# A four-stage cross-attention and adapter block in fp32: each product of three rounded matmuls becomes one plain fp32 matmul

### What is the reference?

```python
x = x + L0_xattn(layernorm(x), ctx, ...)   # 32 heads of 32, 8 key/value heads, 1024 context rows
x = x + L0_ffn(layernorm(x), ...)          # x @ W_base.T + b, and top 2 of 8 experts of rank 16
x = x + L1_xattn(layernorm(x), ctx, ...)   # 32 heads of 128, 4 key/value heads, keys from ctx and x: 1536
x = x + L1_ffn(layernorm(x), ...)          # top 16 of 64 experts of rank 8

# L1_xattn
hidden_states = jnp.concatenate([context, latents], axis=1)
q = (latents @ Wq).reshape(b, q_len, N_KV_HEADS, N_GROUPS, HEAD_DIM)
k = (hidden_states @ Wk).reshape(b, kv_len, N_KV_HEADS, HEAD_DIM)
v = (hidden_states @ Wv).reshape(b, kv_len, N_KV_HEADS, HEAD_DIM)
scores = jnp.einsum('bqhgd,bkhd->bhgqk', q, k) * scale
attn = jax.nn.softmax(scores.astype(jnp.float32), axis=-1).astype(q.dtype)
out = jnp.einsum('bhgqk,bkhd->bqhgd', attn, v)
return out.reshape(b, q_len, N_HEADS * HEAD_DIM) @ Wo
```

### What was edited?

Three things change.

- A product of three rounded matmuls is one matmul on the fp32 operands. The high and low copies, and the instructions on ACT, POOL and DVE that made them, are gone. The rings of weights are now plain (4 slots, 2 for the query weights of layer 1). Layer 0's packed scores stay in fp32r; its values are one plain fp32 matmul per block of 128 keys for all tiles.
- The context is loaded once per batch and stays in SBUF, as do layer 1's keys and values, which went through DRAM before.
- Batches and head groups are Python loops: the program is written out. In layer 1 the maximum and the exponential work on 512 columns instead of 1536, and the evacuations of the turned exponentials are divided between ACT (one in three) and DVE.

```diff
-            def mm3(o, wh, wl, mh, ml, start, stop, check=True):
-
-                pe.matmul(o, wh, mh, start=start, stop=False, skip_group_check=not check)
-                pe.matmul(o, wh, ml, start=False, stop=False, skip_group_check=not check)
-                return pe.matmul(o, wl, mh, start=False, stop=stop, skip_group_check=not check)
...
-                        pe.wait_ge(g_lo, G(b, w0 + c) + extra)
+                        wait_g(w0 + c)
                         first, last = c == 0, c == n - 1
                         for k in range(8):
                             if first and before is not None:
                                 before(k)
-                            for o, wh, wl, mh, ml, opens, check in chunks[c][1](c, s, k):
-                                mm = mm3(o, wh, wl, mh, ml, first and opens, last, check)
+                            for o, stationary, moving, opens, check in bank(c, slot(w0 + c), k):
+                                mm = pe.matmul(o, stationary, moving, start=first and opens, stop=last, skip_group_check=not check)
...
-                    for i in range(2):
-                        c, m = 2 * u + i, slice(i * T, (i + 1) * T)
-                        if u < UT - 1:
-                            pe.matmul(o, vw[:, g % 2, c, 0:VW], ph0[:, n % RP0, m], start=c == 0, stop=False)
-                            mm = pe.matmul(o, vw[:, g % 2, c, 0:VW], pl0[:, n % RP0, m], start=False, stop=False)
-                        else:
-                            mm = pe.matmul(o, vx[:, g % 2, i, 0:VW], ex[:, j % 2, m], start=False, stop=c == C0 - 1)
+                    for i in range(2):
+                        c = 2 * u + i
+                        mm = pe.matmul(ps[0:VW, OB0[j % 2], :], v0[:, c, q, :], e0[:, n % RE0, i * T:(i + 1) * T], start=c == 0, stop=c == C0 - 1)
                     mm.then_inc(pv0_done, 1)
...
+                    def scores1(j, c):
+
+                        n = j * C1 + c
+                        t, k = c // 3, c % 3
+                        if c == 0:
+                            pe.wait_ge(q_out, head1(b, h, j) + 1)
+                        if n >= SR1:
+                            pe.wait_ge(e_done, chunk1(b, h, j, c) - SR1 + 1)
...
+                        pe.matmul(ps[:, n % SR1, :], q1[:, j % 2, t * P:(t + 1) * P], k1[:, h, k * 512:(k + 1) * 512],
+                                  start=True, stop=True).then_inc(s_ready, 1)
...
                     for j in range(R1):
...
+                        for c in range(C1):
+                            turn1(j, c)
+                            ahead = ahead1(j, c)
+                            if ahead is not None:
+                                scores1(*ahead)
+                            if c < 4 and j + 2 < R1:
+                                q_project(j + 2, [c + 4])
+                            if c >= 8 and j + 3 < R1:
+                                q_project(j + 3, [c - 8])
+                            pending.append((j, c))
+                            while len(pending) > LAG1 or pending[0][0] < j:
+                                pv1(*pending.pop(0))
+                            if c == 6:
+                                spread_inverses(j)
...
-            with pe.Fori(0, B) as b:
...
+            for b in range(B):
+                batch(b)
```

More of the change, by code:

```diff
@@ L155, in block_program @@
+        xf = sb("xf", [P, DC, T], F32)
         with ExitStack() as part:
-            v0h = sb("v0h", [P, C0, KV0 * HD0], F32R, part)
-            v0l = sb("v0l", [P, C0, KV0 * HD0], F32R, part)
-            with ExitStack() as inner:
[L159 to L182, removed]
@@ L183, in block_program @@
-        with ExitStack() as part:
+            cx = sb("cx", [P, DC, S], F32, part)
+            k0h = sb("k0h", [P, 2, S], F32R, part)
+            k0l = sb("k0l", [P, 2, S], F32R, part)
+        e1 = sb("e1", [P, 2 * TT, S1], F32)
+        with ExitStack() as part:
+            kp = sb("kp", [P, 3, S], F32R, part)
+            qp = sb("qp", [P, 2, R0, T], F32R, part)
+            qh = sb("qh", [P, KV0, T], F32R, part)
+            ql = sb("ql", [P, KV0, T], F32R, part)
+            v0 = sb("v0", [P, C0, KV0, VW], F32, part)
+            nmh = sb("nmh", [R0, T], F32R, part)
+            nml = sb("nml", [R0, T], F32R, part)
+            rb0 = sb("rb0", [P, T], F32, part)
+            low0 = sb("low0", [P, 2, T], F32, part)
@@ L184, in block_program @@
+        with ExitStack() as part:
+            k1 = sb("k1", [P, KV1, S1], F32, part)
+            v1 = sb("v1", [P, C1, KV1 * HD1], F32, part)
+            with ExitStack() as inner:
+                eT = sb("eT", [P, RT1, T], F32, inner)
+                q1 = sb("q1", [P, 2, T], F32, inner)
+                rb1 = sb("rb1", [P, T], F32, inner)
+                qw = sb("qw", [P, NQR, DC, P], F32, inner)
             bias_sb = sb("bias_sb", [P, D], F32, part)
@@ L446, in store @@
-                def store(i, acc, dst_h, dst_l):
-                    wait(acc_evac, b * NACC + (acc + 2))
-                    high, low = stage(i)
-                    sp.dma_start(dst_h, high.bitcast(F32)).then_inc(st_done[STAGE[i]], 16)
-                    sp.dma_start(dst_l, low.bitcast(F32)).then_inc(st_done[STAGE[i]], 16)
-                def wait_stores(first, last):
-                    for slot in sorted(set(STAGE[first:last])):
-                        wait(*stored(b, max(i for i in range(first, last) if STAGE[i] == slot)))
@@ L457, in k0_dst @@
-                def k0_dst(part, i):
-                    return k0s[ds(b, 1), part, (i // 2) * P:(i // 2 + 1) * P, (i % 2) * T:(i % 2 + 1) * T].rearrange("a p s -> p (a s)")
-                def k1_dst(part, h, s0):
-                    return k1s[ds(b, 1), part, h, :, s0:s0 + T].rearrange("a p s -> p (a s)")
-                def v1_dst(part, c):
-                    return v1s[ds(b, 1), part, c].rearrange("a p n -> p (a n)")
+                    if c == 0 and b > 0:
+                        wait(t_ready, b * H1 * C1)
@@ new lines, in batch @@
+                    load_ctx(c)
+                    if c == 3:
+                        if b > 0:
+                            for t in range(TT):
+                                wait(ev_dve, (b - 1) * NED + D_ORDER.index(("bw", 2 * t + 1)) + 1)
+                                sp.dma_start(out[b - 1, t * P:(t + 1) * P], x[:, t, :]).then_inc(out_stored, 16)
+                            wait(out_stored, b * TT * 16)
+                        sp.dma_start(x[:, :, :], x_in[b].rearrange("(t p) d -> p t d", p=P)).then_inc(x_landed, 16)
@@ new lines, in pack_k, with pack_q @@
+                def pack_k(q):
+                    for r in range(3):
+                        lo = q % 4 * HD0
+                        sp.dma_start(kp[r * HD0:(r + 1) * HD0, q % 3, :].bitcast(F32),
+                                     (k0h, k0l)[r // 2][lo:lo + HD0, q // 4, :].bitcast(F32)).then_inc(k_packed[q % 3], 16)
+                def pack_q(q, j):
+                    for r in range(3):
+                        sp.dma_start(qp[r * HD0:(r + 1) * HD0, q % 2, j, :].bitcast(F32),
+                                     (qh, ql)[r % 2][j * HD0:(j + 1) * HD0, q, :].bitcast(F32)).then_inc(q_packed[q % 2][j], 16)
@@ new lines, in pack_max, with store_sum @@
+                def pack_max(q):
+                    wait(mx0_done, item0(b, q, 2 * GT) + (2 if q + 1 < KV0 else 1))
+                    for r, row in ((0, nmh), (1, nml)):
+                        sp.dma_start(qp[NK0 + r:NK0 + r + 1, q % 2, :, :].bitcast(F32), row[:, :].bitcast(F32)).then_inc(m_packed[q % 2], 16)
+                def store_sum(q, j):
+                    wait(sum0_out, head0(b, q, j) + 1)
+                    sp.dma_start(sum0s[b:b + 1, q, j * T:(j + 1) * T], low0[HD0:VW, j % 2, :]).then_inc(sum0_stored[j % 2], 16)
@@ new lines, in load_sums, with store_inverses, load_inverses @@
+                def load_sums(q):
+                    wait(sum0_stored[0], sum0_count(b, q, 2))
+                    wait(sum0_stored[1], sum0_count(b, q, 3))
+                    sp.dma_start(sum0[:, :], sum0s[b, q].rearrange("(p n) -> p n", p=P)).then_inc(sum0_landed, 16)
+                def store_inverses(q):
+                    wait(inv0_done, b * KV0 + q + 1)
+                    sp.dma_start(inv0s[b, q].rearrange("(p n) -> p n", p=P), inv0[:, :]).then_inc(inv0_stored, 16)
+                def load_inverses(q):
+                    wait(inv0_stored, (b * KV0 + q + 1) * 16)
+                    if b * KV0 + q > 0:
+                        wait(act0_done, b * KV0 + q)
+                    for j in range(R0):
+                        sp.dma_start(rb0[j * HD0:(j + 1) * HD0, :],
+                                     inv0s[b:b + 1, q, j * T:(j + 1) * T].to_broadcast([HD0, T])).then_inc(rb0_landed, 16)
@@ L531, in _ @@
+                for q in range(4, KV0):
+                    load_g(G_Q0 + q, wq0_tile(q))
                 load_g(G_WO0, rows(wo0, 0))
+                load_g(G_WO0 + 1, rows(wo0, 1))
```

(208 more changed lines are left out.)

1232 lines of the change are left out of this document (392 added, 840 removed).

### What did one profiled run look like?

The page is one execution under the profiler, slowest core; times in us unless marked ns, Lnnn a source line. Parts: engine busy times, 40 slices in busy tenths (PEclk is TensorE's granted clock), DMA queues, the critical chain, the costliest instruction groups (busy, mean ns, idle before and its releaser), DMA issues.

```text
span 3782.0 us, 50720 instructions
## 1 busy us (share of the span) xinstructions
PE 3584.5 (95%) x16896; PEld 2804.7 (74%) x16896; DVE 1948.3 (52%) x2504; ACT 1767.7 (47%) x2487; POOL 1179.2 (31%) x591
## 2 busy tenths in 40 slices
PE   8999999899999999999889999998999999999998
PEld 7666678787787787787676656786877877877876
DVE  5666212455455455455556663124554554554555
ACT  3678522454354454454236785224543544544542
POOL 5688743111111111111256887431111111111112
PEclk9999999999999999999999999999999999999999
DMA  5111334202002002000251113342021020021002
GB/s 176 42 43 29 101 115 137 78 29 68 29 29 67 29 29 67 29 29 28 74 176 44 41 29 101 115 137 78 29 68 29 29 67 29 29 67 29 29 28 73
DMA packets 187100, 231.86 MB, mean 61 GB/s; under 512 B 19728, under 2 KB 128272, under 8 KB 186832
## 3 DMA queue, kind: packets, MB, share of 16 engines
q1 hardware_dynamic: 186832, 228.36, 19.2%
HBM read 181.64 MB, written 33.82 MB: 57 GB/s over the span
## 4 chain that ended last, share of the span: by engine, by line
issue 71%; POOL 27%; PE 1%; POOLq 0%; DVE 0%; ACT 0%; DVEq 0%
POOL pl L1308 10%; POOL gl L1308 9%; POOL qwl L1308 4%; POOL cl L1308 2%; POOL act L1369 0%; PE ps L672 0%; PE ps L673 0%; PE ps L674 0%; POOL x L1395 0%; POOL rstd L1322 0%; POOL vw L1340 0%; POOL kp L1349 0%; POOLq L1311 0%; PE ps L738 0%; POOL vx L1341 0%
## 5 line engine op out<-in xcount | busy, mean ns | idle before, releaser
L1066 ACT ACTIVATE ph<-ps 128x512 fp32r<-128x512 f32 x768 | 457.1, 598 | 811.3 <-PE ps L813 811.3
L1308 POOL TENSOR_TENSOR gl<-graw,gh 128x1024 fp32r<-128x1024 f32 (+1 forms) x204 | 420.7, 2063 | 1177.5 <-ACT gh L1066 1177.5
L1444 DVE TENSOR_TENSOR pl<-ps,ph 128x512 fp32r<-128x512 f32 x768 | 520.9, 685 | 391.3 <-ACT ph L1066 391.3
L1658 DVE TENSOR_REDUCE nmax<-ps 128x1 f32<-128x1536 f32 x256 | 449.8, 1757 | 388.6 <-PE ps L674 388.6
L1308 POOL TENSOR_TENSOR qwl<-qraw,qwh 128x1024 fp32r<-128x1024 f32 x64 | 152.4, 2381 | 1271.6 <-ACT qwh L1066 1271.6
L1066 ACT ACTIVATE gh<-graw 128x1024 fp32r<-128x1024 f32 (+1 forms) x204 | 188.5, 924 | 674.3 <-PE ps L674 632.6
L1308 POOL TENSOR_TENSOR pl<-e,ph 128x1024 fp32r<-128x1024 f32 x192 | 454.2, 2382 | 94.2 <-ACT ph L1150 93.2
L813 PE MATMUL ps<-ident,e 128*128 128x128 f32 x3072 | 457.4, 272 | 5.9 <-ACT e L1237 5.7
L813 PEld LDWEIGHTS ps<-ident,e 128*128 128x128 f32 x3072 | 380.0, 141 | 107.5 <-ACT e L1237 11.2
L1237 ACT ACTIVATE e<-ps,nmax 128x1536 f32<-128x1536 f32 x256 | 394.2, 1540 | 89.6 <-DVE nmax L1658 89.6
L1519 DVE TENSOR_REDUCE half<-ps 128x1 f32<-128x512 f32 x512 | 344.7, 687 | 116.1 <-PE ps L761 113.5
(11 more groups left out here) (179 smaller groups left out, 6477.0 us busy)
## 6 DMA issues: line engine op xcount, KB each, us to landing
graw<-in_wo_dram SPq DMA_DIRECT2D x80, 512.0 KB, 3.3
qraw<-in_wq_dram SPq DMA_DIRECT2D x64, 512.0 KB, 4.1
craw<-in_ctxT_dram SPq DMA_DIRECT2D x32, 512.0 KB, 3.7
graw<-in_w_kv_dram SPq DMA_DIRECT2D x48, 256.0 KB, 2.7
graw<-in_wq_dram SPq DMA_DIRECT2D x16, 512.0 KB, 4.5
qp<-qh SPq DMA_DIRECT2D x128, 64.0 KB, 2.0
graw<-in_wbase_dram SPq DMA_DIRECT2D x16, 512.0 KB, 3.4
graw<-in_w_kv_dram SPq DMA_DIRECT2D x16, 512.0 KB, 3.8
```

What stands on the lines that cost most here:

```text
L1066: return sc.activation(o, i, ACT.Copy, scale=scale)
L1308: return po.tensor_tensor(o, i, h.bitcast(F32), ALU.subtract)
L1444: return v.tensor_tensor(o, i, h.bitcast(F32), ALU.subtract)
L1658: v.tensor_reduce(nmax[:, j % 2, t:t + 1], ps[:, s_bank(j, t):s_bank(j, t) + 3, :].rearrange("p a n -> p (a n)"), X, ALU.max, negate=True) ...
```

### How long did it take before?

| what | value |
|---|---|
| time, median of 3 runs (lowest to highest) | 3782.77 us (3780.81 to 3783.23) |
| the profiled execution's own time, its span | 3783.91 us, 3782.0 us |
| TensorE (PE) busy | 3584.5 us, 95% |
| weight loads (PEld) busy | 2804.7 us, 74% |
| DVE, ACT, POOL busy | 1948.3 us, 1767.7 us, 1179.2 us |
| DMA | 231.86 MB, mean 61 GB/s |
| mean granted TensorE clock | 0.986 |
| ACT's waits in layer 1 for TensorE's transposes (`ph` from `ps`, L813) | 811.3 us |
| PE transposes of layer 1's exponentials (L813) | 3072 |
| DVE row maxima: layer 1 (1536 columns), layer 0 (512 columns) | 256 of 1757 ns, 512 of 687 ns |
| ACT exponentials of layer 1 (1536 columns) | 256 of 1540 ns |

### Did it help?

Run time went up by 16.3%.

| | before | after |
|---|---|---|
| time, median of 4 runs each | 3782.36 us | 4400.06 us |
| ratio, 95% interval | | 1.1634 (1.1613 to 1.1654) |
| the profiled execution's own time, its span | 3783.91 us, 3782.0 us | 4399.62 us, 4397.6 us |
| TensorE busy, and idle (span less busy) | 3584.5 us, 197.5 us | 4336.4 us, 61.2 us |
| mean granted TensorE clock | 0.986 | 0.997 |

A forecast was written before the change was run, and what follows sets the result against it. The prediction took TensorE to bound the kernel: 3783 us plus 770 for longer products and layer 0's values, less 110 idle given back, is 4443. Longer cover for waits made it 4430 us, range 4340 to 4530.

The forecast's parts named there:

- The products: On TensorE, 3584 plain fp32 products of 512 columns cost 0.17 us more each, 610 us; 128 half-width ones add about 10.
- Layer 0's values: In layer 0's attention, 192 tiles go from four rounded passes, 0.93 us, to 1.72: 150 us more.
- What is given back: Removed splits, second context load and DRAM trips cost only where TensorE waits: 110 of 198 us idle return.
- The other side: If a plain fp32 product costs 0.59 us, 3584 save 0.10 each, ending near 3400; chance of faster 0.03.

### Why was the prediction right?

The forecast was 4430 us in a range of 4340 to 4530, and the measured time is 4400.06. Direction, limit and main cause were right; the single terms were mis-sized. That the total is off by only 30 us is in part luck. The longer products raised TensorE's busy time by 574 us where 620 was forecast, layer 0's values cost 207 where 150 was, and what came back was 38 + 127 = 165 where 110 was; the errors of -46, +57 and -55 partly cancel.

**The main cause.** The kernel is bound by TensorE, and on it one plain fp32 matmul of 512 columns costs more than the three rounded ones that it replaces: two records of 0.43 us, 0.86, against three of 0.23, 0.68 to 0.69. With only the three rounded matmuls of each product replaced by one plain one in the kernel before, and all splits kept, the time rose from 3779.66 to 4320.74 us: 541 of the 620 us. With only layer 0's value products put back into rounded passes in the kernel after, the time fell from 4400.06 to 4193.46, so those cost 207 us more. The rest of the change is what lies between these two runs, which have the same number of matmuls of each kind (layer 0's value products are 97 columns wide in one and 33 in the other): it saved 4320.74 - 4193.46 = 127. The three make up the 620 us between the kernels (541 + 207 - 127, each rounded), by the way they are formed. The Trainium skill, "FP8 and Floating Point Precision", section "TensorE Precision Notes", says that true fp32 takes four passes through the array. The trace comes near it in what a product costs, 0.86 us or 3.8 times the 0.227 of one rounded pass (the median step in the products with the output weights), though it shows two records and not four.

**The products were oversized.** The step was 3584 products at 0.17 us, 610 us, and 10 for those of half width. With this replacement alone the time rose by 541. TensorE's busy time rose by 574 and its idle time fell by 38, as longer products cover more of each wait. Of the gap between 620 and 574, up to 18 us are the granted clock, 0.986 before and 0.992 in that run: 3782.0 x 0.014 = 53 us short of full speed before, 4318.4 x 0.008 = 35 in that run. The remaining 28 us aren't settled. In layer 1's attention of the kernel after, three rounded matmuls (all on the same operands) in place of one plain one, for 1536 products, saved 242 us, 0.158 each.

**Layer 0's values were undersized.** The step was 192 tiles from 0.93 to 1.72 us, 150 in all; the run that put the rounded passes back measured 207, 1.08 a tile. The pass count was right, but the sum took each matmul at the step it has among its own kind. These products stand between rounded matmuls, and every stay of TensorE in plain fp32 (a tile's plain products between rounded matmuls) cost 0.31 us more. In the last group of heads, where nothing else interferes, two tiles took 4.69 us with one stay and 5.00 with two. The plain tiles of the kernel before, from which the sum was read, show next to nothing of this (2.20 us where their steps make 2.18): they are 97 columns wide, and the change made them 33.

**What is given back.** The step was that removed splits and transfers are mostly off the path and return 110 us of 198 us idle. All of the rest of the change returned 127, of which 98 were TensorE's idle time (160 us with plain products and splits, 61.6 without splits). The low parts of turned exponentials, context and layer 1's queries held TensorE for 26.3, 25.8 and 14.7 us in the run that kept them. Together with the 38 us that longer products cover by themselves, idle time fell from 198 to 61 us. Busy time fell by 28 us besides: up to 14 are clock (0.992 to 0.995, 35 us short of full speed against 21), and the other 14 no run here takes apart. The 127 also hold a loss: 64 tiles of layer 0's values are plain in both of these runs and became 33 columns wide, an estimate of 64 x 0.31 = 20 us. What writing out the loops did by itself wasn't tried.

**The other side.** The way to 3400 us, one record of 0.59 us for a product, did not come: a product is two records at steps of 0.43.

### What carries over to other kernels?

Where TensorE is busy for 95% of the time, count its passes before counting anything that other engines do: 1124 us less work on POOL and 64 MB less traffic were worth 127 us together with everything else, and one matmul for three cost 541. A high and low split that needs three rounded passes is faster on TensorE than a plain fp32 product (0.69 against 0.86 us here), as long as the splits keep up on the engines beside it. What a matmul costs is the step from start to start in a row of its own kind (0.227 and 0.43 us here, not the recorded 0.39 and 0.59), and a product whose shape changes has to be read again where its neighbours are of another kind: at 33 columns each stay in plain fp32 cost 0.31 us that 97 and 128 columns didn't show.

### What did the runs show that was not expected?

In layer 0's attention of the kernel after, a stay of TensorE in plain fp32 between fp32r matmuls costs about 0.31 us beyond its passes, 0.10 to 0.11 at each of three places: at the last rounded matmul before it, at its end, and at the first rounded matmul after it. The weight load of the first matmul of the new kind starts with that matmul, where in a row of rounded ones it starts a step earlier.

The change of kind alone doesn't do this. It shows only where the plain products are 33 columns wide. In the kernel before, with 97 columns between the same neighbours, a stay took 2.20 us for steps of 2.18. In the kernel after, layer 0's plain query products (128 columns) take turns with rounded matmuls for the row maxima (96 rows, as beside the values): one of each starts every 1.09 us (at 89.03, 90.12 and 91.21), which is 0.86 + 0.23. And in the run with layer 1's score and value products in three rounded passes, the plain query product stands between rounded ones: from 1284.45 to 1285.77 are 1.32 us, and 0.23 + 0.86 + 0.23 make the same.

```profile
1284.45 0.40 PE L499 MATMUL ps<-k,q 128*128 128x512 f32 x1
1284.68 1.02 PE L737 MATMUL ps<-xf,qw 128*128 128x512 f32 x2
...
1285.77 0.40 PE L498 MATMUL ps<-eT,v 128*128 128x512 f32 x1
```

Rounded products of 33 columns show no extra either: with the values back in rounded passes, a tile was eight steps of 0.23, 1.86 us. So by these rows it takes both, 33 columns and plain fp32 beside rounded. No run changed the width alone, and why it matters stays open.

The transposes of layer 1, fp32 too and 128 columns wide, show almost nothing of it between rounded products. In the same run four transposes and six rounded passes (1281.72 to 1283.55) take 1.83 us; with a transpose at 0.11 (four between 1303.93 and 1304.37 in the kernel after) and a pass at 0.23 that is 0.44 + 1.38 = 1.82.

```profile
1281.72 0.60 PE L772 MATMUL ps<-ident,e 128*128 128x128 f32 x4
1282.08 0.48 PE L497 MATMUL ps<-k,q 128*128 128x512 f32 x1
...
1283.55 0.60 PE L772 MATMUL ps<-ident,e 128*128 128x128 f32 x4
```

Saving such changes by pairing layer 0's value products gained only 7 us in all (4393.10 against 4400.06): with them bunched, the matmuls whose maxima DVE takes from two banks in turn came closer together and waited about as long.
